# The hand-over from the fourth to the fifth graph layer: two tiles kept on the chip

### What does this kernel compute?

```python
# fourth layer (g3): h = x @ W1, 768 -> 4 heads of 512
as_n = einsum('nhd,hd->nh', h, a_src);  ad_n = einsum('nhd,hd->nh', h, a_dst)
alpha = segment_softmax(leaky_relu(as_n[src] + ad_n[dst]), dst)
out = segment_sum(alpha[:, :, None] * h[src], dst).reshape(N, 4 * 512) + b1
h = elu(out)
# fifth layer (g4): the same with one head, 2048 -> 768
```

### Which lines change?

The last head's tiles 0 and 1 are no longer stored to `raw3`: `finish` writes their 512 columns straight into `xin[0]` and `xin[1]` of the fifth layer, beside the columns of heads 0 to 2, which SP loads during head 3 (`begin_late`). Then SP loads the bias once the last weights block of head 3 is done. DVE prepares tile 0 ahead of `finish` of tile 5 and tile 1 ahead of `finish` of tile 6. On PE the first two tiles are written out ahead of the loop, and project(0) (`project_first`) does the row blocks 0 to 7 of both chunks, waits for the second half of the weights, and does blocks 8 to 15. SP's loop over input tiles begins with tile 2. Some buffers have other places (`og`, `sjunk`), and the counts of stores are lower by one for each of the two buffers.

```diff
@@ SP
         def load_vectors(e, L):
+            if L.late:
+                e.wait_ge(L.v_in, L.since["v_in"] + 16)
             for u, r in enumerate((L.al, L.ar)):
                 ...
-            if L.src_bias is not None:
+            if L.src_bias is not None and not L.late:
@@ gat_sync
-                with e.Fori(0, HT) as i:
+                with e.Fori(1 if L.late else 0, HT) as i:
@@ new, called first in gat_to_gat
+        def begin_late(e, L, following):
+            done = (L.H - 1) * L.D
+            e.wait_ge(L.r_ready, L.since["r_ready"] + L.H)
+            e.wait_ge(L.leaned, L.since["leaned"] + 2 * T * (L.H - 1))
+            for u in range(2):
+                e.wait_ge(L.stored[u], L.since["stored"][u] + 16 * (HT * (L.H - 2) + 1))
+                e.dma_start(following.xin[u][:, 0:done], by_tile(following.src)[:, u, 0:done]).then_inc(following.x_in[u], 16)
+            e.wait_ge(L.p_ready, L.since["p_ready"] + 4 + 2 * T * L.H)
+            e.dma_start(following.xbias, over(following.src_bias)).then_inc(following.v_in, 16)
@@ POOL, store(h)
+                        if isinstance(h, int) and h == L.H - 1 and j < 2:
+                            continue
@@ PE
-            for c in range(2):
+            for c in range(1 if L.late else 2):
                 e.wait_ge(L.w_in[c], L.since["w_in"][c] + 16)
+            def project_first():
+                before = layers[3]
+                e.wait_ge(L.xt_ready, L.since["xt_ready"] + 2 + G)
+                e.wait_ge(before.out_done, before.since["out_done"] + 2 + T * before.H)
+                for part in range(2):
+                    if part == 1:
+                        e.wait_ge(L.w_in[1], L.since["w_in"][1] + 16)
+                    for c, (at, w) in enumerate(L.chunks):
+                        for k in range(part * L.KT // 2, (part + 1) * L.KT // 2):
+                            ins = e.matmul(banks[2 + c][0:P, 0:w], L.xt[0][:, k, :], L.w_sb[:, k, at:at + w],
+                                           start=(k == 0), stop=(k == L.KT - 1))
                             ...
+            if L.late:
+                for u in range(2):
+                    both(u, u, False)
@@ DVE
+        def low_half(e, st, L, t, u, i):     # wait x_in; add the bias; minimum with 0
+        def elu_half(e, L, t, u):            # wait for ACT's exponential; last step
...
-            e.wait_ge(L.v_in, L.since["v_in"] + L.vectors)
+            if not L.late:
+                e.wait_ge(L.v_in, L.since["v_in"] + L.vectors)
@@ score, tile 0
+                if L.late and t == 0:
+                    e.wait_ge(L.v_in, L.since["v_in"] + L.vectors)
@@ finish
+                            o = layers[4].xin[j][:, h * L.D + at:h * L.D + at + w] if kept else L.og[j % 2][:, at:at + w]
+                            ins = e.tensor_scalar(o, src, rd[:, 1:2], None, ALU.mult)
@@ the end of the fourth layer on DVE
-            finish(L.H - 1, 1)
+            following = layers[4]
+            for d in range(HT):
+                if d < 2:
+                    if d == 0:
+                        e.wait_ge(following.v_in, following.since["v_in"] + 16)
+                        e.wait_ge(L.out_done, L.since["out_done"] + 2 + T * (L.H - 1) + HT)
+                    low_half(e, st, following, d, d, 0)
+                    elu_half(e, following, d, d)
+                finish(L.H - 1, 1, [d])
```

More of the change, by code:

```diff
@@ L121, in __init__ @@
         self.batched = width == 64
+        self.late = k_tiles == 16
         self.groups = [(g, min(4, k_tiles - g)) for g in range(0, k_tiles, 4)]
@@ L150, in __init__ @@
             er_in=[16 * n * self.batched for n in of], r2_in=[48 * heads * self.batched] * 2, z_in=[16 * n * spill for n in of_dma], e_ready=2 * T * heads, leaned=2 * T * heads * (not self.batched),
-            p_ready=2 * T * heads, p_free=2 * heads, ag_ready=banks, out_done=banks, stored=[8 * banks * (heads > 1 and not self.batched)] * 2)
+            p_ready=2 * T * heads, p_free=2 * heads, ag_ready=banks, out_done=banks, stored=[(8 * banks - 16) * (heads > 1 and not self.batched)] * 2)
         self.since = {k: [0, 0] if isinstance(v, list) else 0 for k, v in self.totals.items()}
@@ L284, in graph_transformer @@
         XN_AT = ACC_AT + T * C
+        OG_AT = S_AT + 5 * 2048 + 2 * 16 * P
         KEPT_AT = Z_AT + T * 513
@@ L390, in graph_transformer @@
             else:
-                L.sjunk = carve(at, P, 384).bitcast(BF16)
+                L.sjunk = carve(Z_END if L.late else at, P, 384).bitcast(BF16)
             vectors_at = MADE_AT if L.spill else S_AT - 2 * L.F
@@ L423, in graph_transformer @@
                 width = HT * 64 if L.batched else L.D
-                L.og = [carve(at + u * width, P, width) for u in range(2)]
-                at += 2 * width
+                og_at = OG_AT if L.spill else at
+                L.og = [carve(og_at + u * width, P, width) for u in range(2)]
+                at += 2 * width if L.batched else 0
                 L.rt = [carve(at + u * P, 2 * T, P) for u in range(2)]
@@ L765, in p_is_free @@
             e.wait_ge(L.p_free, L.since["p_free"] + 2 + 2 * L.H)
+        def begin_late(e, L, following):
[7 more added lines that the diff above has]
+            e.dma_start(following.xbias, over(following.src_bias)).then_inc(following.v_in, 16)
         def gat_to_gat(e, L, following):
+            if following.late:
+                begin_late(e, L, following)
             e.wait_ge(L.p_free, L.since["p_free"] + 2 + 2 * L.H - 1)
@@ L805, in gat_gpsimd @@
             if L.spill:
-                with e.Fori(0, L.H) as h:
+                with e.Fori(0, L.H - 1) as h:
                     store(h)
+                store(L.H - 1)
         def moe_gpsimd(e, M):
@@ L953, in gat_tensor @@
             transposes(0, 0)
-            for c in range(2):
+            for c in range(1 if L.late else 2):
                 e.wait_ge(L.w_in[c], L.since["w_in"][c] + 16)
+            def project_first():
[9 more added lines that the diff above has]
+                                           start=(k == 0), stop=(k == L.KT - 1))
+                            if c == 0 and k == 0:
+                                ins.then_inc(L.x_free, 1)
+                        if part == 1:
+                            ins.then_inc(L.zp_ready, 1)
             def both(t, u, last):
@@ L959, in both @@
                     transposes(t + 1, 1 - u)
-                project(t, u)
+                if L.late and isinstance(t, int) and t == 0:
+                    project_first()
+                else:
+                    project(t, u)
             def spread_el(tiles):
@@ L984, in spread_r @@
                 ins.then_inc(L.r_spread, 1)
-            with e.Fori(0, HT - 2) as i:
+            if L.late:
+                for u in range(2):
+                    both(u, u, False)
+            with e.Fori(1 if L.late else 0, HT - 2) as i:
                 for u in range(2):
@@ L1573, in norm_b @@
             e.tensor_scalar(o, x, small[0:P, 24 + 2 * u:25 + 2 * u], inv, ALU.subtract, ALU.mult).then_inc(done, 1)
+        def low_half(e, st, L, t, u, i):
+            x = L.xin[u]
+            e.wait_ge(L.x_in[u], L.since["x_in"][u] + 16 * (i + 1))
+            st.add(e.tensor_tensor(x, x, L.xbias, ALU.add))
+            st.wait()
+            e.tensor_scalar(L.low[u], x, 0.0, None, ALU.min).then_inc(L.half_prep, 1)
+        def elu_half(e, L, t, u):
+            x = L.xin[u]
+            e.wait_ge(L.mid, L.since["mid"] + t + 1)
+            e.scalar_tensor_tensor(out=x, in0=L.low[u], scalar=-1.0, in1=x, op0=ALU.add, op1=ALU.max).then_inc(L.prepped, 1)
         def gat_vector(e, st, L):
-            e.wait_ge(L.v_in, L.since["v_in"] + L.vectors)
+            if not L.late:
+                e.wait_ge(L.v_in, L.since["v_in"] + L.vectors)
             if L.batched or L.inner is None and not L.spill:
@@ L1598, in prep @@
                     return
-                e.wait_ge(L.x_in[u], L.since["x_in"][u] + 16 * (i + 1))
                 if L.prep == "ln":
+                    e.wait_ge(L.x_in[u], L.since["x_in"][u] + 16 * (i + 1))
                     norm_a(e, st, x, u, L.half_prep)
@@ L1603, in prep @@
                     return
[L1605 to L1609, removed]
+                low_half(e, st, L, t, u, i)
+                elu_half(e, L, t, u)
             def score(t, u):
+                if L.late and t == 0:
+                    e.wait_ge(L.v_in, L.since["v_in"] + L.vectors)
                 e.wait_ge(L.z_ready, L.since["z_ready"] + RING + len(L.chunks) * (t + 1))
@@ L1639, in gat_vector @@
                 st.wait()
-            prep(0, 0, 0)
-            prep(1, 1, 0)
+            if not L.late:
+                prep(0, 0, 0)
+                prep(1, 1, 0)
             if L.batched:
@@ L1790, in finish @@
                     st.wait()
-                    if L.H > 1:
-                        e.wait_ge(L.stored[j % 2], L.since["stored"][j % 2] + 16 * (HT * h + j // 2))
```

(4 more changed lines are left out.)

1 line of the change is left out of this document (removed).

### What does the profiler show before the change?

One profiled execution on the slowest core, in us unless ns is written; L12 is line 12 of the kernel. 1 busy time (PEld: TensorE's weight loads), 2 busy tenths in 40 slices (PEclk: granted clock), 3 DMA queues, 4 the chain that ended last, 5 costly groups with the idle time before them and its releaser, 6 DMA issues.

```text
span 3376.8 us, 45520 instructions
## 1 busy us (share of the span) xinstructions
PE 2912.6 (86%) x14693; PEld 2161.4 (64%) x14694; DVE 1935.8 (57%) x3777; ACT 1124.6 (33%) x1815; POOL 132.6 (4%) x189
## 2 busy tenths in 40 slices
PE   6877799998879999896969579989994998997994
PEld 4544688886568888764657434468883665565772
DVE  6757999984789999556431034586641233632113
ACT  0111677774247777522013211121110220211110
POOL 0000000000000000000001110000000000000112
PEclk9988799998969999998979889989997999997995
DMA  2010111111011110100125542122213100122444
GB/s 68 0 35 29 51 61 48 45 46 42 0 55 46 55 57 38 50 0 25 60 93 201 188 114 73 42 76 84 76 48 119 49 37 20 36 96 97 166 140 146
DMA packets 80461, 228.86 MB, mean 68 GB/s; under 512 B 14017, under 2 KB 26763, under 8 KB 77465
## 3 DMA queue, kind: packets, MB, share of 16 engines
q1 hardware_dynamic: 57641, 164.33, 13.5%
q0 software_dynamic: 16304, 47.67, 4.8%
q10 hardware_dynamic: 6400, 15.36, 1.3%
HBM read 175.10 MB, written 54.94 MB: 68 GB/s over the span
## 4 chain that ended last, share of the span: by engine, by line
PE 39%; DVE 6%; DMA 5%; issue 2%; ACT 1%; SPq 0%; POOL 0%; ACTq 0%; DVEq 0%; POOLq 0%
PE psum L1052 15%; PE psum L947 10%; PE psum L1180 4%; PE psum L1189 4%; PE psum L1019 2%; DMA arena<-y_rows,arena 1%; DVE arena L1620 1%; DMA y_rows<-arena 1%; DMA arena<-xn_rows,arena 1%; PE psum L1128 1%; DVE arena L1944 1%; DMA arena<-raw 1%; PE psum L1162 1%; PE psum L1167 1%; DVE arena L1742 1%
## 5 line engine op out<-in xcount | busy, mean ns | idle before, releaser
L947 PE MATMUL psum<-arena 128*125 128x384 f32 (+1 forms) x1840 | 661.9, 518 | 7.7 <-ACT arena L1292 7.7
L1082 PEld LDWEIGHTS psum<-arena 125*125 125x125 f32 x4800 | 587.8, 193 | 58.3 <-DVE arena L1753 7.1
L1082 PE MATMUL psum<-arena 125*125 (+1 forms) x4800 | 573.5, 273 | 4.9 <-DVE arena L1753 4.9
L947 PEld LDWEIGHTS psum<-arena 128*125 128x125 f32 x1840 | 344.4, 190 | 297.8 <-issue 114.2
L1052 PE MATMUL psum<-arena 125*125 125x256 f32 (+3 forms) x2040 | 510.6, 411 | 4.8 <-DVE arena L1800 4.2
L1052 PEld LDWEIGHTS psum<-arena 125*125 125x125 f32 x2040 | 381.9, 188 | 123.4 <-DVE arena L1800 4.5
L1072 PE MATMUL psum<-arena,spread 126*125 126x313 f32 (+1 forms) x1304 | 432.7, 455 | 31.8 <-DMA arena<-r_rows 27.6
L1753 DVE SCALAR_TENSOR_TENSOR arena<-arena,edge_counts 125x625 f32<-125x625 f32 x480 | 382.2, 804 | 72.3 <-ACT arena L1380 71.1
L1367 ACT ACTIVATE arena<-arena,el 125x625 f32<-125x625 f32 x464 | 373.8, 806 | 1.0 <-DMA arena<-el_rows 1.0
L1686 DVE CUSTOM_DVE_ANT_0 arena<-arena,no_edge_bias 125x1250 bf16<-125x1250 f32 x250 | 363.2, 1453 | 6.1 <-DMA arena<-el_rows 2.5
L1380 ACT ACTIVATE arena<-psum,el 125x625 f32<-125x625 f32 x326 | 255.0, 782 | 221.9 <-PE psum L1072 210.6
(11 more groups left out here) (215 smaller groups left out, 2661.7 us busy)
## 6 DMA issues: line engine op xcount, KB each, us to landing
arena<-el_rows SPq DMA_DIRECT2D x49, 610.4 KB
arena<-in_L_ffn_W SPq DMA_DIRECT2D x16, 1152.0 KB, 9.0
y_rows<-arena SPq DMA_DIRECT2D x47, 384.0 KB, 2.4
arena<-r_rows SPq DMA_DIRECT2D x22, 610.4 KB
arena<-in_L_w SPq DMA_DIRECT2D x16, 768.0 KB, 6.2
arena<-in_L_gnn_W SPq DMA_DIRECT2D x4, 3072.0 KB, 15.1
raw<-arena POOLq DMA_DIRECT2D x40, 250.0 KB, 2.9
arena<-raw SPq DMA_DIRECT2D x10, 1000.0 KB
```

The lines of the kernel that those rows point to most:

```text
L947: ins = e.matmul(bank[0:P, 0:w], L.xt[u][:, k, :], L.w_sb[:, k, at:at + w], start=(k == 0), stop=(k == L.KT - 1))
L1082: ins = e.matmul(banks[2 + half][0:P, d * 65:(d + 1) * 65], Ph[half][:, s, d * P:(d + 1) * P], L.z[:, s, h, :], start=(s == 0), stop=(s == ...
```

### What were the times without the change?

| | us |
|---|---|
| median of 3 runs | 3382.75 (3378.55 to 3393.71) |
| the profiled execution, its own time | 3378.56 |
| its span | 3376.8 |
| PE busy in the span | 2912.6 |
| head 3's sums, the second half, start and length | 2526.57, 43.48 |
| start of the fifth layer's first projection | 2622.28 |

### What did the forecast say?

PE bounds the kernel, so time is won where it stands still. Project(1) ending at 2628.5 instead of 2665.7 gains 37.2 us: 3378.56 to 3341.4 profiled, plus 4.2 for the median, 3345.5; 8-in-10 range 3335 to 3357.

### Faster or slower?

The kernel now needs 1.2% less time.

Three runs of the changed kernel took 3334.98 to 3350.60 us, median 3337.54, against 3378.55 to 3393.71, median 3382.75: a ratio of 0.9877, 95% interval [0.9849, 0.9905]. In five more runs beside nine of the kernel before it was 0.9858 [0.9838, 0.9879]. All runs of these two kernels that were made, 24 of before and 8 of after, have means of 3381.6 and 3337.9: 43.7 us apart, give or take 5.2.

A forecast was written before the change was run, and what follows sets the result against it.

The forecast's parts named there:

- The hand-over: From head 3's last sums into the fifth layer's projections: a gain of 37.2 us.
- PE goes straight on: After head 3's sums: two turns end at 2574.7, project(0) at 2595.4, with 3.5 us cover for the weights' second half.
- Early loads and preparation hidden: During head 3's sums: bias there 13 us early, finish of tile 5 0.2 us late, tile 6 1 us; cost nothing.
- Tile 2 is late next, in the bias' place of the queue: On SP's queue: tile 2 lands at 2595.6, is prepared at 2603.5, and PE stands still for 8.1 us.
- The clock: After PE's stop for tile 2: 1.2 GHz for some 4.55 us of work, 2.0 us lost.
- Steady state keeps up: From project(1) on: tile 3 is ready at 2626.5, inside the projection; the old order holds and all moves as one.
- The total: Whole kernel: profiled execution 3341.4 us, median 4.2 us above it, so 3345.5 forecast.
- Rival A: At PE's stop for tile 2: it lands early at 2589.6, stop 2.1 us, clock stays; 3337.5 us; chance 0.14.
- Rival B: At that stop: tile 2 one place later, 3353.3 us, or half clock through project(1), 3366; chance 0.12.
- C: In head 3's second half: DVE's new wait for late loads holds PE, making the kernel slower; chance 0.02.
- D: In project(0): PE held at the weights' second half, up to 8 us costing nothing; chance without gain 0.04.

The follow-up runs named there:

- e1: Changed kernel with input tile 2 loaded ahead of the two vectors, all other waits kept: median 3331.99 us, ratio to before 0.9852.
- e2: Changed kernel with tile 2 loaded ahead of the vectors and waiting only for its own store and free buffer: median 3329.41 us, ratio to before 0.9841.
- e5: Changed kernel, order of vectors then tile 2 kept, but neither waits for the last stores: 3337.22 us in one run.
- e6: Changed kernel with SP's bias load issued late, behind the first half of the fifth layer's weights: 3360.12 us in one run.
- e3: Changed kernel with waiting by halves undone, so PE awaits both weight halves before the first projection: 3348.41 us in one run.
- e8: Changed kernel, queue order kept, with each vector load and tile 2's load split into 120 and 5 partitions: median 3338.23 us, ratio to before 0.9868.

### Why was the prediction right?

**The hand-over, as a sum: 37.2 forecast, 37.8 measured.**

- *PE goes straight on.* Forecast: two turns, project(0) from 4.7 us after the sums, done 25.3 after them, no wait for the second half. Measured: 2572.15 - 2567.12 = 5.0, done at 25.8, no gap. The two turns took 0.4 us more than two of the steady state (2 x 2.30).
- *Early loads and preparation hidden.* The bias went out at 2501.44, within 0.1 us of the last weights block; the divisions of tiles 5 and 6 moved by 0.1 and 0.4 us against head 3's own sums (0.2 and 1 forecast); head 3's second half took 43.48 us in both kernels.
- *Tile 2 is late next, in the bias' place of the queue.* Forecast: landing 25.6 us after the sums, a stop of 8.1 us. Measured: 24.7 and 6.72. The mechanism stands (e1, e2, e5); the term was 1.4 us too large, 0.9 of it because tile 2 landed sooner after the sums than the bias had, the rest because PE was later. One reading under it was weaker than I wrote: that "each lands 7.7 us behind the one before" is shown by tile 0 alone (2603.33 - 2595.64). The addition of tile 1 at 2611.07 has no wait for a DMA in its row; DVE was busy with tile 0 until then. The forecast needed only the bias' place, and that held.
- *The clock.* Forecast: half clock for 4.55 us of work, 2.0 us lost. Measured: 5.8 us of work until it was back (2599.68 to 2605.5), 2.4 us lost. Of all these only two reach the sum, since PE's 0.5 us is hidden in the stop: the landing, 0.9 earlier, and the clock, 0.4 more. With 0.15 from the length of a projection (20.81 us in the timeline, 20.66 in the chain) they make the 0.6 us between 37.2 and 37.8.
- *Steady state keeps up.* Project(2) starts 24.13 us after project(1) started, project(3) 22.97 after that, as before: no tile later than 2 is waited for.

**The total.** For the profiled execution I forecast 3341.4; it was 3337.5, of which 2.9 lie ahead of the change, 0.6 in the hand-over and 0.3 behind it. For the median I had added 4.2 us because before's profiled execution was the fastest of its three. The 24 runs of before bear that out: their mean is 3381.6, 3.0 above that execution. Even so the forecast for the median is 8 us too high: 1.2 because before's median lies that far above the mean of the 24, 0.6 in the hand-over, 0.3 between after's median and the mean of its eight, and 5.9 by which the means differ by more than the 37.8 us of the hand-over (43.7). These 5.9 stay open, as said; where 24 runs of one kernel range from 3370.1 to 3393.7, medians of three can differ by as much. That after's profiled execution came within 3.9 us of its forecast is in part luck too: head 3's end alone moves by 10.

**The rivals.** Rival A gave 3337.5, the very median measured, but it is not what happened: its landing at 19.5 us, its stop of 2 us and its clock without a fall are all absent. (Its 2.1 us, "too short for the clock to fall", are doubtful besides: see the last section.) A total that agrees does not show a mechanism. Rival B did not occur: the clock came back within project(1). C's mechanism is real and was covered (e6). D's wait would have cost little, as written: a start of project(0) 9.8 us later costs 1.9 in e3.

### What carries over to other kernels?

When a hand-over between two stages is shortened, look at once for the load that comes next in the same queue: it was hidden by the stop that has just been removed, and moving what stands ahead of it in that queue to behind it (here two vectors not needed yet) was worth 8.4 us here, more than preparing two tiles between the sums (6.4). Parts of such a change don't add: waiting by halves was worth 1.9 us with the next wait in place and 10.0 without it. And read the gain between two marks inside the profile: here it repeated within 0.2 us, where whole executions spread over 20.

### What did the runs show of the hardware?

- Loads over 125 partitions ran at a DMA share of a third (132 GB/s); split into 120 and 5 they had a share of 0.96 but 222 GB/s, while the weights over 128 partitions moved 421 GB/s in the window of the earlier trace rows.
- The clock's delays are not fixed. It left full speed 3.8 us after PE stopped before the change, 2.3 in the changed kernel, 2.0 in e5, 4.7 in e3 and 2.2 in e8, where a stop of only 2.34 us brought it down to half for 3.3 us of work; in the changed kernel it took 5.8 us of work to come back. I had counted a stop of 2.1 us as too short. No run had a stop of just that length, but the falls after 2.0 and 2.2 us show that it need not be.
